# A graph network's expert passes: W_in folded into the first pass, W_out into the third

**Profile.** How to read it: one execution, slowest core, us unless ns; L and a number is a source line. 1 busy time by engine, 2 the same in 40 slices (tenths; PEclk the granted TensorE clock), 3 DMA queues, 4 the chain that set the end, 5 groups by cost and what they waited for, 6 DMA issues and landing times. The chain is left out here.

```text
span 8283.1 us, 149959 instructions
## 1 busy us (share of the span) xinstructions
PE 6772.3 (82%) x51098; PEld 4970.7 (60%) x51098; DVE 3911.7 (47%) x11484; ACT 2104.7 (25%) x6166; POOL 3351.8 (40%) x3404
## 2 busy tenths in 40 slices
PE   4999768888886888888688888867767766989899
PEld 2555457676775677677567776755555554545455
DVE  7777534444443444444344554446666662112111
ACT  3555312222221222222133333322222220000000
POOL 0000055555554555555455555536666661000000
PEclk6999879999997999999799999975555557999999
DMA  5444355554444544445444444434444445656565
GB/s 152 139 119 126 115 160 145 143 143 140 140 129 148 143 142 140 138 143 147 133 135 138 141 138 136 139 89 124 128 124 124 126 124 187 196 170 198 175 202 161
DMA packets 714971, 1188.63 MB, mean 144 GB/s; under 512 B 258882, under 2 KB 512998, under 8 KB 712163
## 3 DMA queue, kind: packets, MB, share of 16 engines
q0 software_dynamic: 200640, 601.97, 26.1%
q1 hardware_dynamic: 466786, 447.42, 18.0%
q10 hardware_dynamic: 46784, 129.65, 4.4%
HBM read 993.57 MB, written 185.20 MB: 142 GB/s over the span
## 5 line engine op out<-in xcount | busy, mean ns | idle before, releaser
L557 POOL DMA_INDIRECT ring<-parts,src_idx x2496 | 2452.0, 982 | 1950.7 <-PE sums L707 687.1
L1209 PEld LDWEIGHTS hid<-agg,big 128*128 128x128 f32 x9408 | 1155.6, 196 | 140.2 <-issue 105.9
L1209 PE MATMUL hid<-agg,big 128*128 128x128 f32 x9408 | 1190.6, 280 | 58.8 <-issue 43.5
L2360 PE MATMUL agg_ps<-sheet,big 128*128 128x448 f16 x6174 | 1196.4, 354 | 33.6 <-DMA sheet<-adj 33.6
L1170 PE MATMUL y<-big,strong 128*128 128x256 f32 x4704 | 1126.2, 387 | 40.6 <-issue 21.3
L557 POOL DMA_INDIRECT ring<-rows_yh,src_idx x832 | 838.0, 1007 | 565.4 <-issue 220.3
L677 DVE TENSOR_TENSOR acc<-acc,sums 128x128 f32 x624 | 180.3, 289 | 1678.6 <-DMA acc<-in_edge_type 1171.4
L2360 PEld LDWEIGHTS agg_ps<-sheet,big 128*128 128x128 bf16 x6174 | 605.9, 99 | 582.5 <-DMA sheet<-adj 35.8
L1170 PEld LDWEIGHTS y<-big,strong 128*128 128x128 f32 x4704 | 862.7, 191 | 150.9 <-issue 51.4
L1093 ACT ACTIVATE strong<-hid,s_b 128x128 f32<-128x128 f32 x2352 | 665.3, 368 | 892.6 <-PE hid L1209 615.2
L707 PE MATMUL sums<-onehot,ring 128*128 128x64 bf16 x14976 | 614.5, 196 | 284.1 <-issue 211.6
(11 more groups left out here) (377 smaller groups left out, 8497.9 us busy)
## 6 DMA issues: line engine op xcount, KB each, us to landing
sheet<-adj SPq DMA_DIRECT2D x294, 784.0 KB, 4.2
ring<-parts,src_idx POOLq DMA_INDIRECT x2496
adj<-big ACTq DMA_DIRECT2D x7, 5488.0 KB
adj<-acc ACTq DMA_DIRECT2D x7, 5488.0 KB
hp<-parts SPq DMA_DIRECT2D x147, 192.0 KB
relb<-rel_rows ACTq DMA_DIRECT2D x106, 256.0 KB
parts<-cut SPq DMA_DIRECT2D x99, 192.0 KB, 1.8
h<-rows SPq DMA_DIRECT2D x147, 128.0 KB
```

What stands on the lines that cost most here:

```text
L557: nc.gpsimd.indirect_dma_start(ring[:, k, 0:YH] if edge_net else ring[:, k, :], None, table, bass.IndirectOffsetOnAxis(ap=src_idx[:, i * R ...
L1209: ins = nc.tensor.matmul(p["hid"][:, bank_at, j * P:(j + 1) * P], w["s1"][:, k, e, j * P:(j + 1) * P], s["agg"][:, k, :], start=(k == 0), ...
L2360: last = nc.tensor.matmul(ps[:, g % 2, 0:HALF_COLS], now[:, b, c, :], sheet[:, k, s * HALF_COLS:(s + 1) * HALF_COLS], start=(b == 0 and c ...
```

**Old kernel.**

| what | value |
|---|---|
| median of 3 runs | 7056.86 us (7054.11 to 7063.53) |
| span of the profiled execution | 8283.1 us |
| PE, DVE, ACT, POOL busy in it | 82%, 47%, 25%, 40% |
| mean granted TensorE clock | 0.849 |
| gathers of 1536-byte rows; of the net pass | 2496; 832 |

**Reference program.**

```python
h = x @ W_in + b_in                         # x: the normed rows, 128 wide; h: 256 wide
for l in range(3):
    agg = segment_sum(h[src], dst) / deg    # deg = max(number of edges in, 1)
    logits = concat([h, agg]) @ router_W[l] + router_b[l]     # 8 experts, the best two
    weak = relu(agg @ weak_W[l] + weak_b[l])                  # 4 experts, 256 -> 256
    sh = relu(agg @ strong_W1[l] + strong_b1[l])              # 4 experts, 256 -> 512
    strong = sh @ strong_W2[l] + strong_b2[l]                 # 512 -> 256
    moe = gates (softmax over the best two) times experts
    h = h + sigmoid(h @ conf_W[l] + conf_b[l]) * moe
return h @ W_out + b_out                    # 256 -> 128
```

**Modification.**

- **First pass.** `Layer0` and the first layer no longer multiply by W_in. They store the normed rows themselves, 128 wide, cut in three (`parts128[1]`); `rows256[0]` and `parts256[0]` are not written. The pass gathers rows of 768 bytes; the one-hot sums take three matmuls a tile, and `acc` has one half. A new class `Layer1In` works on a 128-wide `agg`. It uses folded tables: `weak_in` = W_in times weak_W, `s1_in` = W_in times strong_W1, `router_in`. The bias b_in goes through the same matrices and is kept as three bf16 rows (`bias`), added by a matmul with only 3 rows of contraction (`has`, which is 1 where a node has edges) behind each f32 product. h itself is made per block (`h_in`, 128 to 256), for the residual.
- **Folding for the first pass** is done in step 0 by `fold_pe`, `fold_act`, `fold_dve`: 12 pairs of 512-column f32 matmuls, 6 copies, and 6 cuts of five DVE operations on 3 partitions. The raw weak_W and strong_W1 of this pass are loaded earlier, by SP in the short `far_sums` phase behind the first layer (`ahead`); W_in and b_in with the small tables.
- **Third pass.** A new class `Layer1Out` has `s2_out` = strong_W2 times W_out, and `down_b_out`. The downs make 128 columns and no longer 256; the experts' biases and the downs are mixed 128 wide. `row_t` and `h_out` now take h plus the weak experts only and stand inside the block's own step (PE at 10 and 14 of 16), no more in the late part; the norm's chain moves forward in the late part. Folding in step 0, from its sixth sixteenth on: 5 rounds of 8 transposes, 2 copies on ACT, 8 f32 products of 128 columns, 1 copy on DVE. strong_W2 is loaded first there.
- All `sums` matmuls of a group are now in a burst whatever the width. The second pass, the net pass and the dense layer are as they were.

The core of the diff:

```diff
-            PE = "agg_w deg_col h_t h_wl h2_t h_win"
+            PE = "agg_w deg_col h_t h_wl"
...
+        class Layer1In(Layer1):
...
+                for j in range(4):
+                    to, at = p["hid"][:, bank_at, j * P:(j + 1) * P], self.S1_AT + e * 2 * H + j * P
+                    nc.tensor.matmul(to, w["s1_in"][:, e, j * P:(j + 1) * P], s["agg"][:, :], start=True, stop=False)
+                    ins = nc.tensor.matmul(to, s["bias"][:, at:at + P], s["has"][:, :], start=False, stop=True)
...
+                def weights(n):
+                    if n >= 3:
+                        pe.wait_ge(self.sem["fold_act"], n - 1)
+                    for a in range(2):
+                        ins = nc.tensor.matmul(p["hid"][:, n % 3, :], w["turned_in"][:, a, :], self.raw(n, a),
+                                               start=(a == 0), stop=(a == 1))
...
+        class Layer1Out(Layer1):
...
+                for k in range(4):
+                    ins = nc.tensor.matmul(y, s["strong"][:, e % 2, k, :], w["s2_out"][:, k, e, :], start=(k == 0), stop=(k == 3))
...
+                if l == 0:
+                    work = Layer1In(1, w, w_in, b_in)
+                    edge_pass(parts128[1], D, work, prologue=load_experts(l, w))
+                else:
+                    work = Layer1Out(l % 2, w, last) if l == 2 else Layer1(l % 2, (l + 1) % 2, w)
+                    edge_pass(parts256[l % 2], H, work, prologue=load_experts(l, w))
```

More of the change, by code:

```diff
@@ L507, in over @@
                             if not (work.LATE and eng is nc.sync):
-                                step(0, [])
+                                step(0, [work.fold(eng)] if work.LATE else [])
                             if work.LATE and eng is nc.sync:
@@ L760, in tile @@
                                 pe.wait_ge(added, i * GROUPS + (g + 1))
-                            burst = width == H
-                            if burst and q < GROUP - 1:
+                            if q < GROUP - 1:
                                 return
-                            for j in range(k - q if burst else k, k + 1):
+                            for j in range(k - q, k + 1):
                                 pe.wait_ge(gathered[j], i * 16 + 16)
@@ L844, in leave, with fold, fold_pe, fold_act @@
                 pass
+            def fold(self, eng):
+                for e, f in ((nc.tensor, self.fold_pe), (nc.scalar, self.fold_act), (nc.vector, self.fold_dve)):
+                    if e is eng:
+                        yield from f(eng)
+            def fold_pe(self, pe):
+                yield RING
+            def fold_act(self, act):
+                yield RING
+            def fold_dve(self, dve):
+                yield RING
+            def folded(self, eng):
+                pass
             def loads(self, m, pairs):
@@ L981, in on_dve @@
                 yield 11
-                m.need(self.pe, "h_win")
-                m.done("next_row", nc.vector.tensor_tensor(s["row"][:, :], p["pc"][:, 0:H], self.b_in, ALU.add), wait=True)
-                self.cut_dve(m, s["row"][:, :], s["left"][:, :], [s["cut"][:, c, :] for c in range(PARTS)])
+                m.need(self.act, "h_row")
+                self.cut_dve(m, s["h2"][:, :], s["left"][:, :], [s["cut"][:, c, :] for c in range(PARTS)])
             def on_pe(self, pe, m, i, b, added):
@@ L1133, in on_dve @@
                 yield 5
+                self.before_gates(dve, m)
                 biased(1)
@@ L1264, in late_pe @@
-                for k in range(2):
-                    ins = nc.tensor.matmul(p["misc"][:, 0:D], s["ht2"][:, k, :], self.last["w_out"][:, k, :],
-                                           start=(k == 0), stop=(k == 1))
-                m.done("h_out", ins)
-                yield 12
-                m.need(self.act2, "h_row")
-                m.done("h2_t", nc.tensor.transpose(p["misc"][:, 0:P], s["hn"][:, :], ident[:, :]))
-                yield 14
-                m.need(self.act2, "h2_t_sb")
@@ L1330, in late_dve @@
                 self.mix(m, "next_row", row, p["y"][:, 1, 0:H], NW + 3, row)
-                if not self.last:
-                    self.cut_dve(m, row, s["left"][:, :], [s["cut"][:, c * H:(c + 1) * H] for c in range(PARTS)])
-                    return
-                yield 6
-                m.need(self.pe2, "h_out")
-                m.done("x_part", nc.vector.tensor_tensor(s["u"][:, :], p["misc"][:, 0:D], self.last["b_out"], ALU.add), wait=True)
+                self.cut_dve(m, row, s["left"][:, :], [s["cut"][:, c * H:(c + 1) * H] for c in range(PARTS)])
@@ L2540, in go, with load_down @@
                     count[sem] += 16
+                def load_down():
+                    for k in range(4):
+                        rows = slice(k * P, (k + 1) * P)
+                        go(w["s2"][:, k, :, :], t["L1_gnn_strong_W2"][l, :, rows, :].rearrange("e p f -> p e f"), down)
+                if l == 2:
+                    load_down()
                 with nc.allow_non_contiguous_dma("router rows and columns of biases"):
```

766 lines of the change are left out of this document (544 added, 222 removed).

**Outcome.** The kernel now needs 1.4% less time.

| kernel | median, us | against before, 95% interval |
|---|---|---|
| before | 7058.64 (7054.11 to 7063.53, 4 runs) | |
| changed | 6955.69 (6953.35 to 6970.1, 4 runs) | 0.9857 [0.9845, 0.987] |
| forecast | 6770 (6570 to 6930) | |

What follows compares the result with a forecast made beforehand. PE's 21.9 us a step and POOL's 20.7 of gathers were taken as close bounds. Terms summed to -475 profiled (8283 to 7808); for the median, the middle between 6652 and 6884 gave 6770, range 6570 to 6930.

Steps and rivals of the forecast that it cites:

- 6652: Median if the profiled saving of 475 us is scaled by 7057/8283, giving -405.
- First layer, -39: First layer before pass 1: halved products -28, shorter work behind the last batch -8, spare block -3.
- Folding and loads, +10: Start of passes 1 and 3: folding 0 and 5, loading tables earlier 4, two more small loads 1.
- Pass 1, -266: Loop of pass 1: PE's step falls 5.5 us, from 21.9 to 16.4, times 48 blocks.
- Pass 3, -168: Loop of pass 3: 16 products made 128 wide and not 256, 3.5 us less a step.
- gap of 1226 us: Profiled span 8283.1 less median 7056.9; the forecast placed it in the gather loops, leaving 1088 for each.
- Floor rival, 6884 (0.25): Passes 1 and 3 become bound by POOL's gathers at 1.25 us; pass 1 gives only 47; 6884, chance 0.25.
- -12: Work after the last gather: -8 for two blocks of pass 1 and -4 after pass 3's loop.
- All paid (0.15): POOL is faster without the profiler and PE alone binds, so all 475 us are saved: 6582, chance 0.15.
- Waits back (0.05): Pass 3's new chain costs 144, folding holds first blocks by 45, pass 1 at its floor: 7067, chance 0.05.
- Clock (0.05): PE of pass 1 idles each step and is granted 1.2 GHz, 32.8 us a step: 7370, chance 0.05.
- What would show it wrong: Signs: pass 1 clock near 0.5, `folded` waits over 20 us, PE waits on `with_row`, or pass 2 changed.

Runs made afterwards that it cites:

- padded version: Changed kernel with pass 1's bias rows padded with zeros from 3 to 128 rows of contraction, bf16 as before: 6903.78 us, ratio 0.9784.
- grouped: Changed kernel with each up's four f32 products first, then its four bias matmuls: 6912.66 us, ratio 0.9794; a first form, losing part of the sums: 6909.95 us.

**Why the prediction was wrong.**

Two steps failed. The matmuls with 3 rows of contraction were priced too low, and PE's savings were half counted as time saved although POOL's pace of 1.25 us a gather stood right under them. With the padded rows PE is rid of the first error, and the kernel takes 6903.78. So 52 of the 186 us between 6770 and 6955.69 come from the 3 rows, with the low clock beside them, and the other 134 are still missing without them: the forecast lay midway between 6652, where all of PE's savings count, and 6884, where the gathers hold, and the gathers do hold. Without the 3 rows the time would have been inside the range.

By its own steps:

- **First layer, -39**: the first gather comes 42 earlier. Right.
- **Folding and loads, +10**: first `agg` 39.3 and 41.1 us after the first gather, in both kernels. Nothing was lost there. The stretches between the passes came to +6.6, +1.6 and -19.4, where I had forecast -8, 0 and -4.
- **Pass 1, -266**: +17 in the loop. The first step that failed is the price of the ups, 0.057 us for a bias matmul "by `h_t`" and with "no discount" for its 3 rows. I looked for a discount and took none as the cautious end. It was a surcharge: a matmul whose rows of contraction differ from its neighbour's was priced by the row of six like ones in a burst. Product and bias take 0.575, not 0.28. At full clock that is 4.5 a step in the ups; the weak pairs and the router add 0.3 each, the low clock 0.7. Together it eats the whole 5.5. The price of the pair is shown by padding (0.333), by 64 rows (0.575) and by one row of f32 (0.83). Why the clock fell isn't shown. The second step is that even 17.3 us of PE's work a step, near the 16.4 forecast, gives a loop of 1060.5, 15 less than before and not 266: only with half the gathers left out does it fall to 900.1. The terms for sums, `h_t` and the second halves of the products were right: sums 1.60 for 1.50.
- **Pass 3, -168**: -70 in the loop, 1.65 a step of the 3.5 forecast, and -19 behind it. PE, idle for 1 us in forty steps there before, now waits 1.3 a step: 24.1 us in forty steps for gathers, 0.6 each (0.75 by the run with half of them), 16.2 for `agg`, 0.4, and 10.7 for the norm's `u`, 0.3. The last two are the cost that I bounded at 0 to 3 a step and took as 0. The remaining 0.6 lies in PE's own work: 0.3 in the downs, 0.2 in the sums, 0.1 in the ups. Why the downs take more than half isn't shown.
- **The frame.** The steps of 28.8 and the gap of 1226 us came from one long execution. I took PE's step from its full-clock rows, which held: 21.9 there, 22.07 in the second one. But I split the 1226 into a story about the profiler slowing POOL; both executions have POOL at 1.251. That story is what made me take the middle. The *floor* rival rested on POOL's pace being hard, and that was right: 832 gathers at 1.251 are 1041, and no version with all gathers has an expert pass's loop under 1057.
- **Floor rival, 6884 (0.25)**: its mechanism holds. The padded version is what it describes, 6903.78: loops of 1060.5 and 1057.1, 16 to 20 above 1041. The changed kernel itself doesn't reach the floor in pass 1. The rival's "-47" came to -15: the loop before was 1075 and not 1088, and the padded one ends 20 above 1041. That the padded version comes so near to 6884 is in part luck: what its loop of pass 1 lacks, -15 for -47, it gains behind its first and third loop, -33 for -12.
- **All paid (0.15)** needed POOL faster without the profiler. The profiled execution at 1.251 a gather spans 6954.2, and the timed runs take 6953.35 to 6970.1, so it isn't.
- **Waits back (0.05)** had pass 3's new chain at 3 us a step. The waits for `agg` and `u` are 0.7, and the folding cost nothing.
- **Clock (0.05)** expected a low clock from idle time. There was none in pass 1 (894.00 of 894), and the clock still fell to 0.96 with 3 rows, and to 0.73 with one row in f32. The grouped and the padded version are nearer to what it describes, with PE idle 2 and 3 us a step, and have 0.96 and 0.97 over forty steps, not 0.50. So a part of the loss is the clock's, but not by this mechanism.
- **What would show it wrong** named waits and a clock near 0.5; not a step whose matmuls are all there, with no gap between them, and slower.

The version with 128 rows beats both kernels: 6903.78 us against 6955.69 and 7058.64. It costs two memsets and an SBUF buffer with 125 more rows in use.

**What to carry to other kernels.**

Price a small matmul by a row in which it stands between the same neighbours, not by a burst of its own kind: where rows of contraction change from one matmul to the next, each change cost 0.1 to 0.2 us here, more than the matmul. Pad short contractions with zeros to the neighbours' rows, or put them together in a run. Ask also what stands next: here three different cures of the ups (grouped, padded, left out) all end at loops of 1058 to 1063, since the gathers take that long. And before pricing off one profiled execution whose span doesn't match the timed runs, compare it with a second: the same kernel gave 8283 and 7057.

**What the runs showed of the hardware.**

- **In these traces the weights of a matmul with another number of rows aren't loaded under the running one**: with 128 rows behind 128, the load starts 0.11 us ahead of its matmul (1304.09, 1304.20); with 3 behind 128, or 128 behind 3, with it (1311.49, 1311.65). The Trainium skill, "TensorE: Matmul & The Clock Gate", section "LDWEIGHTS (loading the stationary operand)", says that a load takes the same time whatever the rows; by duration the trace agrees, 0.09 for 3 rows and 0.10 for 128. The Trainium skill, "TensorE: Matmul & The Clock Gate", section "The mechanism", says in its list of what overlaps that loads overlap with running matmuls only where their row groups differ, though its text before that also names a background weight buffer. Here it is the 128-row loads over the same rows that overlap, and the ones with other rows that don't; the measurement decides for this case.
- **A change of type by itself is nearly free at 128 rows**: f32 and bf16 in turn at 128 rows, 0.333 a pair against 0.28 from the two in bursts.
- **The granted clock fell though the profile shows no gap on PE.** Over forty steps of pass 1 the time at the lower level (1.2 GHz) is 0 with 64 rows (2.4 GHz throughout), 65 us with 3 rows in the changed kernel and 68, 51 and 44 in the three other traces with its pass 1, and 764 us with one row in f32. It isn't the number of rows alone: in the last the type differs too, and padded to 128 rows, with PE idle 119 us of the 868, it is 51. Why isn't shown.
- **A gather's pace doesn't depend on its bytes**: 1.251 us from start to start (median) for rows of 768 and 1536 bytes and for the 1024 of the net pass alike.
